# A contiguous copy of the strided keys, and their mask carried in spare rows of the score operands, in an eight-core two-layer kernel

### What is the reference?

```python
x = x + linear_attention(layernorm(x)) + mixture_of_experts(layernorm(x))      # layer 0
xn = layernorm(x)
x = x + sparse_attn(xn) + fourier_mix(xn)                                      # layer 1

# inside sparse_attn (BLOCK = 64, GBL = 4, NEG = -10000.0)
k_str = k[:, :, :Lg].reshape(B, Hn, ns, GBL, d)[:, :, :, -1, :]                # every fourth key
v_str = v[:, :, :Lg].reshape(B, Hn, ns, GBL, d)[:, :, :, -1, :]
fk = concatenate([broadcast(k_str), fk_loc], axis=-2)
fv = concatenate([broadcast(v_str), fv_loc], axis=-2)
w = einsum('bhnqd,bhnkd->bhnqk', fq, fk) * scale + concatenate([mstr, mloc], axis=-1)
o1 = einsum('bhnqk,bhnkd->bhnqd', softmax(w), fv)
```

### What was edited?

The key buffers get 128 more columns (KC = TOK + NG), which hold a contiguous copy of the own strided keys; the A and S steps read those. The copy of head group 0 is made by GpSimd and DVE, that of the others by a second subtraction on GpSimd for each key piece, and the DMAs that spread the keys carry 768 columns of 26 rows where they carried 640 of 32. The mask matmul of the own-strided S step goes. In its place rows 28 to 31 and 60 to 63 of the strided keys hold, for each of the eight blocks, 0 or MASK (later keys) or FAR (keys of the same block), built once by a matmul of two small tables on TensorE and copied by ScalarE; the queries get a 1 in the row of their block through the matmul that already adds the maximum. The strided keys of a query's own block are thus dropped from the own-strided part, and the local values and their column of ones are scaled by 2 at every fourth key. The two memsets of key buffers 1 and 2 become two SBUF-to-SBUF DMA copies of buffer 0, which now wait for one expert more, and DVE, GpSimd and SyncE wait for the first of them.

```diff
+KC = TOK + NG
-        KE = GH * TOK // (2 * HF)
+        KE = GH * KC // (2 * HF)
...
-                    n = TOK if g else PIECES[0][1][2]
+                    n = KC if g else PIECES[0][1][2]
                     for r in range(GH):
-                        rows = slice(32 * r, 32 * r + 32)
+                        rows = slice(32 * r, 32 * r + KM)
...
-            sp.wait_ge(kz_clear, 1)
+            sp.wait_ge(rows_ready, 1)
+            sp.wait_ge(h_ps, 2 * E + 2 * KE)
+            sp.dma_start(kz[1].bitcast(F32), kz0[:, :, :].bitcast(F32)).then_inc(kz_copied, 16)
+            sp.wait_ge(kz_copied, 16)
             wk.run(layer1, EARLY_STEPS)
-            sp.wait_ge(kz_clear, 2)
+            sp.dma_start(kz[2].bitcast(F32), kz[1].bitcast(F32)).then_inc(kz_copied, 16)
+            sp.wait_ge(kz_copied, 2 * 16)
...                                              # ScalarE: values, and the mask rows of the keys
-                                            .rearrange("p (j h e) -> p j h e", h=NH, e=HD), ACT.Copy)
+                                            .rearrange("p (j h e) -> p j h e", h=NH, e=HD), ACT.Identity,
+                                            scale=twice[:, 1:2] if lo else 1.0)
...
+                    if c == 1 and e == 1:
+                        act.wait_ge(rank_ps, 1)
+                        act.wait_ge(kz_clear, 1)
+                        for r in range(GH):
+                            last = S.activation(kz0[:, r, TOK:KC], bank[6][:, 0:P], ACT.Copy)
+                        last.then_inc(rows_ready, 1)
...                                              # GpSimd
+                    if side == "K" and lo < OWN:
+                        at = every(lo, hi)
+                        if g:
+                            G_.tensor_tensor(ks[:, g % 2, strided(lo, hi)], halves[0][:, at], halves[1][:, at].bitcast(F32),
+                                             ALU.subtract)
...
-            pool.wait_ge(h_ps, 2 * E + 2 * KE)
-            link(G_.memset(kz[1].bitcast(F32), 0.0))
-            link(G_.memset(kz[2].bitcast(F32), 0.0))
-            pool.sem_inc(kz_clear, 1)
             wk.run(layer1, EARLY_STEPS)
             root(slice(*CHUNKS[1]), 4)
+            pool.wait_ge(qk_ready, 2)
+            pool.wait_ge(kz_copied, 16)
+            for r in range(GH):
+                rows = slice(32 * r, 32 * r + KM)
+                G_.tensor_copy(kz0[rows, r, strided(lo, hi)], ks[rows, 0, every(lo, hi)]).then_inc(strided_ready, 1)
+                pool.wait_ge(strided_ready, r + 1)
...                                              # DVE, the last key piece of group 0
+                        for dst, at in ((strided(lo, hi), every(lo, hi)), (slice(lo, hi), slice(0, n))):
+                            last = V.scalar_tensor_tensor(out=kz[0][rows, r, dst], in0=bank[wk.misc()][rows, at],
...                                              # TensorE, A step
+                        pe.wait_ge(strided_ready, 2 * n + 2)
-                    mm(first[:, 0, :, :], q, k[:, two, ST - 1:OWN:ST], True, False, skip_group_check=True)
+                    mm(first[:, 0, :, :], q, k[:, two, TOK:KC], True, False, skip_group_check=True)
...                                              # TensorE, S step
-                        keys = slice(ST - 1, OWN, ST) if part == "own" else slice(OWN, TOK)
+                        keys = slice(TOK, KC) if part == "own" else slice(OWN, TOK)
                         for m, r in enumerate(two):
-                            last = mm(o[:, pair(m)], k[:, r, keys], q, m == 0, part == "other", skip_group_check=True)
-                        if part == "own":
-                            last = mm(o.rearrange("p (m k) -> p m k", m=2), identr[:, :],
-                                      mstr_r[:, pair(p)].unsqueeze(1).broadcast_to([P, 2, PW]), False, True,
-                                      skip_group_check=True)
+                            last = mm(o[:, pair(m)], k[:, r, keys], q, m == 0, True, skip_group_check=True)
```

More of the change, by code:

```diff
@@ L236, in build @@
         mask1 = sb("mask1", [P, NO, KW])
-        mstr, mloc = sb("mstr", [P, OWN]), sb("mloc", [P, P])
-        mstr_r, mloc_r = sb("mstr_r", [P, OWN], F32R), sb("mloc_r", [P, P], F32R)
+        mloc, mloc_r = sb("mloc", [P, P]), sb("mloc_r", [P, P], F32R)
+        rank, pick, twice = sb("rank", [P, P]), sb("pick", [P, P]), sb("twice", [P, 2])
         vall = sb("vaug", [P, (2 + NO) * NH * (HD + 1) + 32 - HD - 1])
@@ L245, in build @@
         hp = [hp01[:, u, :] for u in range(2)] + [W1s[:, 2 * KE + u, :] for u in range(2)]
-        qs, ks, qm = sb("qs", [P, HG, OWN], F32R), sb("ks", [P, 2, TOK], F32R), sb("qm", [P, 2, PW], F32R)
-        kz0 = sb("kz", [P, GH, TOK], F32R)
+        qs, ks, qm = sb("qs", [P, HG, OWN], F32R), sb("ks", [P, 2, KC], F32R), sb("qm", [P, 2, PW], F32R)
+        kz0 = sb("kz", [P, GH, KC], F32R)
         kz12 = W1s[:, 0:2 * KE, :].rearrange("p e n -> p (e n)").rearrange("p (k r c) -> p k r c", k=2, r=GH)
@@ L269, in build @@
         g_const, mask_ready, warm_ready = sem("g_const"), sem("mask_ready"), sem("warm_ready")
+        rank_ready, rank_ps, rows_ready, kz_copied = sem("rank_ready"), sem("rank_ps"), sem("rows_ready"), sem("kz_copied")
+        twice_ready, strided_ready = sem("twice_ready"), sem("strided_ready")
         var_ready, root_ready = sem("var_ready"), sem("root_ready")
@@ L306, in sub, with strided, every @@
             return slice((t - CHUNKS[c][0]) * P, (t - CHUNKS[c][0] + 1) * P)
+        def strided(lo, hi):
+            return slice(TOK + lo // ST, TOK + min(hi, OWN) // ST)
+        def every(lo, hi):
+            return slice(ST - 1, min(hi, OWN) - lo, ST)
         def converted(piece):
@@ L408, in layer1 @@
                     at = 0
+                    act.wait_ge(twice_ready, 2)
                     for lo, hi in V_SLOTS[i]:
@@ L516, in _ @@
                         act.wait_ge(mask_ready, 1)
-                        S.activation(mstr_r[:, :], mstr[:, :], ACT.Copy)
                         S.activation(mloc_r[:, :], mloc[:, :], ACT.Copy).then_inc(identr_ready, 1)
@@ L581, in masks_transposed @@
             def masks_transposed():
-                G_.memset(mstr[:, :], 0.0)
+                G_.memset(rank[:, :], 0.0)
+                G_.memset(pick[:, :], 0.0)
                 link(G_.memset(mloc[:, :], 0.0))
-                G_.affine_select(out=mstr[:, :], in_=mstr[:, :], compare_op=ALU.is_ge, fill=MASK,
-                                 base=-(ST - 1), pattern=[[1, OWN]], channel_multiplier=-ST)
+                pool.wait_ge(early_in, 16)
+                G_.tensor_copy(pick[:, 28:28 + NO], ident[:, 0:NO])
+                G_.tensor_copy(pick[:, 60:60 + NO], ident[:, NO:2 * NO])
+                link(G_.affine_select(out=rank[:, :], in_=rank[:, :], compare_op=ALU.is_ge, fill=MASK,
+                                      base=0, pattern=[[-1, 2 * NO], [0, NG // (2 * NO)]], channel_multiplier=1))
+                link(G_.affine_select(out=rank[:, :], in_=rank[:, :], compare_op=ALU.not_equal, fill=FAR,
+                                      base=0, pattern=[[-1, 2 * NO], [0, NG // (2 * NO)]], channel_multiplier=1))
+                pool.sem_inc(rank_ready, 1)
                 link(G_.affine_select(out=mloc[:, :], in_=mloc[:, :], compare_op=ALU.is_ge, fill=MASK,
@@ L594, in clear @@
             def clear():
-                G_.memset(nm[:, :, :, :, :].bitcast(F32), 0.0)
+                link(G_.memset(nm[:, :, :, :, :].bitcast(F32), 0.0))
+                for half in range(2):
+                    for k in range(PAIRS):
+                        for t in range(2):
+                            block = 28 + 2 * t + half
+                            last = G_.memset(nm[64 * half:64 * half + 64, k, t, k, block:block + 1].bitcast(F32), 1.0)
+                    link(last)
                 G_.memset(vall[:, (2 + NO) * NH * (HD + 1):], 0.0)
-                G_.memset(vaug[:, :, :, HD:HD + 1], 1.0).then_inc(mask_ready, 1)
+                G_.memset(vaug[:, 0:2, :, HD:HD + 1], 1.0)
+                pool.wait_ge(twice_ready, 2)
+                link(G_.tensor_copy(vaug[:, 2:, :, HD], twice[:, 1:2].unsqueeze(2).broadcast_to([P, NO, NH])))
+                pool.sem_inc(mask_ready, 1)
             def masks_clear():
@@ L638, in layer1 @@
                     dst = qs[:, g, lo:hi] if side == "Q" else ks[:, g % 2, lo:hi]
+                    if side == "K" and lo < OWN:
[3 more added lines that the diff above has]
+                                             ALU.subtract)
                     G_.tensor_tensor(dst, halves[0], halves[1].bitcast(F32), ALU.subtract).then_inc(qk_ready, 1)
             wk = Walk()
-            pool.wait_ge(h_ps, 2 * E + 2 * KE)
-            link(G_.memset(kz[1].bitcast(F32), 0.0))
-            link(G_.memset(kz[2].bitcast(F32), 0.0))
-            pool.sem_inc(kz_clear, 1)
             wk.run(layer1, EARLY_STEPS)
             root(slice(*CHUNKS[1]), 4)
+            side, lo, hi = PIECES[0][1]
```

(19 more changed lines are left out.)

### What did one profiled run look like?

The page is one execution under the profiler, slowest core; times in us unless marked ns, Lnnn a source line. Parts: engine busy times, 40 slices in busy tenths (PEclk is TensorE's granted clock), DMA queues, the critical chain, the costliest instruction groups (busy, mean ns, idle before and its releaser), DMA issues.

```text
span 169.9 us, 3095 instructions; the slowest of 8 cores (165.3 to 169.9 us)
## 1 busy us (share of the span) xinstructions
PE 154.6 (91%) x1100; PEld 128.6 (76%) x1100; DVE 101.2 (60%) x337; ACT 83.3 (49%) x171; POOL 43.7 (26%) x55
## 2 busy tenths in 40 slices
PE   6956997599999999998996989999999999999982
PEld 5745986578899999888964977777778686867741
DVE  0374379964646467788564897757575748475020
ACT  3116635143433753424835484656565754555740
POOL 8222145302348730290322162030210020000000
PEclk9999599659999999999999699999999999999997
DMA  5999910000000000000010004000003000000001
GB/s 77 270 304 296 354 52 6 0 0 0 2 4 0 0 0 4 0 0 2 4 48 0 0 21 117 21 0 4 0 2 77 6 0 0 0 4 0 4 0 62
DMA packets 3107, 7.39 MB, mean 43 GB/s; under 512 B 522, under 2 KB 1172, under 8 KB 2964
## 3 DMA queue, kind: packets, MB, share of 16 engines
q1 hardware_dynamic: 2784, 6.78, 13.6%
q10 hardware_dynamic: 308, 0.41, 0.8%
HBM read 5.75 MB, written 0.26 MB: 35 GB/s over the span
## 4 chain that ended last, share of the span: by engine, by line
PE 75%; DVE 10%; DMA 7%; ACT 3%; issue 2%; SPq 1%; DVEq 0%
PE banks L919 73%; DMA experts<-experts_dram 7%; DVE junk L864 2%; DVE xn L675 1%; PE banks L1108 1%; DVE z L745 1%; ACT experts L420 1%; DVE zs L740 1%; DVE actT L790 1%; DVE gt L719 1%; DVE gt L728 1%; DVE x_tok L901 0%; DVE nm L873 0%; DVE nm L875 0%; ACT W1s L377 0%
## 5 line engine op out<-in xcount | busy, mean ns | idle before, releaser
L864 DVE CUSTOM_DVE_ANT_0 junk<-banks,mask 128x384 f32<-128x384 f32 x64 | 32.7, 554 | 10.2 <-PE banks L919 9.6
L919 PE MATMUL banks<-xh,W1s 128*128 128x384 f32 (+1 forms) x128 | 34.3, 342 | 3.1 <-DVE actT L790 3.1
L488 ACT ACTIVATE sil<-banks,pack 128x384 f32<-128x384 f32 (+1 forms) x32 | 16.6, 526 | 23.7 <-PE banks L919 23.7
L420 ACT ACTIVATE experts<-banks 128x512 f32<-128x512 f32 x32 | 19.0, 598 | 18.6 <-PE banks L919 18.6
L919 PEld LDWEIGHTS banks<-xh,W1s 128*128 128x128 f32 x128 | 24.3, 205 | 3.7 <-issue 3.5
L790 DVE SCALAR_TENSOR_TENSOR actT<-banks,pack,sil 128x384 f32<-128x384 f32 (+1 forms) x32 | 17.1, 549 | 9.5 <-ACT sil L488 9.2
L919 PE MATMUL banks<-xl,W1s 128*128 128x384 f32 (+1 forms) x64 | 21.1, 329 | 0.0
L919 PE MATMUL banks<-experts,actT 128*128 128x128 f32 x160 | 20.5, 276 | 0.0
L919 PEld LDWEIGHTS banks<-experts,actT 128*128 128x128 f32 x160 | 19.7, 192 | 1.0 <-issue 0.3
L919 PE MATMUL banks<-experts,vaug 128*32 128x128 f32 (+1 forms) x256 | 15.4, 335 | 0.3 <-ACT experts L420 0.2
L777 DVE SCALAR_TENSOR_TENSOR x_tok<-banks,w,x_tok 128x128 f32<-128x128 f32 x40 | 11.8, 345 | 5.4 <-PE banks L919 4.8
(11 more groups left out here) (183 smaller groups left out, 250.2 us busy)
## 6 DMA issues: line engine op xcount, KB each, us to landing
experts<-experts_dram SPq DMA_DIRECT2D x8, 384.0 KB, 12.9
pack<-pack_dram SPq DMA_DIRECT2D x1, 1028.0 KB, 15.7
W1s<-ks SPq DMA_DIRECT2D x8, 80.0 KB, 2.1
pack<-pack_dram SPq DMA_DIRECT2D x1, 594.5 KB, 10.0
x_tok<-x_dram SPq DMA_DIRECT2D x1, 320.0 KB, 6.5
rcount<-rcount_dram ACTq DMA_DIRECT2D x1, 320.0 KB, 9.7
kz<-ks SPq DMA_DIRECT2D x4, 80.0 KB, 2.1
out_dram<-x_tok SPq DMA_DIRECT2D x2, 128.0 KB, 1.7
```

The lines of the kernel that those rows point to most:

```text
L420: S.activation(pT[:, n % 8, :], bank[score_bank(n)[0]], ACT.Exp, bias=e_["otherm"] if PARTS[i // 2] == "other" else 0.0).then_inc(p_ready, 1)
L488: S.activation(sil[:, u % 2, 0:n], bank[2 * (u % 2)][:, 0:n], ACT.Silu, bias=b1[:, j, e:e + 1]).then_inc(sil_ready, 1)
L864: V.tensor_tensor_reduce(junk[:, 2 * (n % 2) + m, :].rearrange("p (k n) -> p k n", k=3), scores[:, :, m * P:(m + 1) * P], mask1[:, tile, : ...
L919: return pe.matmul(o, l, r_, start=first, stop=last, **k)
```

### What were the times without the change?

| what | value |
|---|---|
| time, median of 3 runs | 172.33 us (171.7 to 184.94) |
| the profiled execution | 171.66 us, span of its slowest core 169.9 us (core 1; others from 165.3) |
| PE / DVE / ACT / POOL busy, share of the span | 91% / 60% / 49% / 26% |
| chain that ended last, by engine | PE 75%, DVE 10%, DMA 7%, ACT 3% |
| from 100 us on, PEld waited for ACT's exponentials (L420) | 6.3 us in 24 waits, longest 0.4 us |
| from 100 us on, PEld waited for the maxima (DVE, L864) | 2.8 us in 7 waits |
| the two memsets of W1s that clear the key buffers (POOL, L643 and L644) | 2.23 us each, at 72.02 and 74.31 us |
| copy of the first key piece into its buffer (DMA, L345) | four DMAs, 2.42 us, from 85.39 us |
| the last key piece written on DVE (L842) | four instructions, 2.02 us, from 92.05 us |
| first A step's matmuls | from 93.48 us |

### What happened to the run time?

Change in run time: -5.8%.

The kernel after takes 0.9415 of the time before, with a 95% interval of 0.9259 to 0.9572; of the 172.63 us median before that is 162.5 us (159.8 to 165.2). The ratio counts as fast only the runs within 1.5% of the fastest of their kernel, which are two of the four after (161.97 and 163.1 us); the middle of all four is 164.55 us (161.97 to 167.34).

The account below looks back on a forecast made before the run. The prediction took TensorE's stream as the limit in the second layer's units. Gains of about 5.3 us less 0.7 added made about -4.6 us, some 167.5 us; it forecast 167.3 us, range 163.8 to 170.6.

Parts of the forecast that it names:

- the sum of the gains: In the second layer's units: mask matmuls 1.8, strided weight loads 2 and strided moving reads 1.5, about 5.3 us, up to 9.
- Half of the mask matmuls count: Own-strided S steps, two per unit, 0.23 us each: little of the first eight returns, all of the second eight, 1.8 us.
- The strided weights, 2 us: Second own pair of each unit: 0.25 us of its 0.59 is the strided weight load; eight pairs give 2 us.
- The strided moving read, counted at 1.5 us: A steps: reading strided keys costs little to perhaps 0.1 us each, 0 to 3 us over 32 steps, counted as 1.5.
- The memsets' removal, counted at nothing: Key buffers: no gain counted; the replacing DMA copies run beside other work from about 75 to 94 us, GpSimd mostly idle.
- The price, 0.7 us: Added: eight DVE instructions instead of four before the first A step, some 0.4 us; mask rows and table matmul, perhaps 0.3.

### Why was the prediction wrong in size?

Direction and the mechanism in the second layer were right. The gain was summed at 4.6 us (from 172.33 that is 167.7; the forecast was 167.3, range 163.8 to 170.6), and it is 10.1 by the ratio of the times (162.5 us, 159.8 to 165.2) and 7.3 by the stretches of the traces that the cores share. The step that failed is the sum of the gains: the end of two GpSimd memsets was put at nothing and gave 1.32 us, and the strided moving read was put at 1.5 us for all 32 A steps (the matmuls that score the queries for their row maxima) and gave 2.2 us in 21 of them. The main cause of the result: in the second layer, where TensorE's stream is the limit, three costs on that stream went away. With each put back alone, the stretch from the first to the eighth of that layer's eight units (a group of heads and two query tiles each), 46.81 us after the change, grew by 2.20 us (strided moving read), 1.74 us (strided weights) and 1.79 us (mask matmul); with all three it was 52.75 us, against 52.87 before, and the whole kernel with these and the memsets put back took 1.006 of the time before. Outside the units, the memsets put back alone made the experts 1.32 us longer, as before.

- **Half of the mask matmuls count: right.** The prediction took 1.8 us for the second own-strided step of each unit (scores against every fourth of the core's own keys) and next to nothing for the first, since the P step behind the first (the multiplication by the values) waits for an exponential. Putting the matmul back into all of them cost 1.79 us in seven units, and the time from the first own pair to the P step was 0.85 us with it and 0.84 without. The line of the P step in the kernel after shows the wait: 0.23 us idle, ended by ScalarE.
- **The strided weights, 2 us: right.** Read from one pair of score matmuls that took 0.59 us against 0.29 for a contiguous one, at 0.25 us in each of eight units; put back alone it cost 1.74 us in seven, 0.25 each. The weight loads themselves show it. From the view of the key buffer's tile, weight loads, ns min/median/max, before and after:

```profile
L919 PEld LDWEIGHTS banks<-qm,kz x64: 186/192/333, 101.7 to 161.9; 128*128 128x128 f32 x64
```

```profile
L971 PEld LDWEIGHTS banks<-qm,kz x64: 186/189/193, 97.6 to 152.1; 128*128 128x128 f32 x64
```

  Of these 64 loads 16 took 307 to 333 ns before and the other 48 186 to 192; after, none took over 193. The Trainium skill, page "Advanced Engine Details and Errata", section "SBUF Cachelines", says that accesses which each fall in another 16-byte line pay a penalty; keys four 4-byte words apart do so, and the trace's 307 to 333 against 186 to 193 ns agree.
- **The strided moving read, counted at 1.5 us: too small.** The prediction had the row that prices it (an A step of three matmuls at 0.47 us), allowed up to 0.1 us for each, and then took half, because a pair of S matmuls with their loads also cost 0.15 us a matmul. Contiguous, the A step takes 0.36 us: the strided read cost 0.105 us, all of what was allowed. The comparison was wrong: the cadence should have been held against a stream of matmuls whose operands are all contiguous. The experts' matmuls of 256 columns start 0.12 us apart in the trace of before (two from 74.17 to 74.42), which is also the A step's cadence after the change.

```profile
74.17 0.40 PE L919 MATMUL banks<-xh,W1s 128*128 128x256 f32 x2
74.42 0.28 PE L919 MATMUL banks<-xl,W1s 128*128 128x256 f32 x1
```

  21 A steps in the units' stretch gave 2.2 us, where 32 were counted at 1.5.
- **The memsets' removal, counted at nothing: wrong.** The prediction looked at the DMA copies that replaced them and noted that GpSimd is mostly idle; what the memsets held up is in none of its terms. While the second memset of 128 x 2560 words ran, DVE's normalisation stood: three instructions that take 0.34 us each elsewhere took 2.15, 1.96 and 0.33, TensorE waited 0.93 us for them, and the experts lost 1.32 us. With the memsets put back, the stretch of 9.39 us was 10.71 again, as before. The trace of before showed it: 2.47 us for three TENSOR_SCALARs at 74.47, beside the memset from 74.31 to 76.54, and 0.60 us for two of them later. All five on core 1, ns min/median/max:

```profile
L675 DVE TENSOR_SCALAR xn<-x_tok,moments,ln x5: 329/345/2149, 74.5 to 88.2; 128x128 f32<-128x128 f32 x5
```

  The Trainium skill, page "SBUF — State Buffer", section "Who interferes with whom", says that a tensor_scalar in a two-port mode and a GpSimd instruction exclude each other for a whole instruction; if this one ran in such a mode, which no run shows, the wait is what that rule leads one to expect, and the trace agrees with its 2.15 against 0.34 us.
- **The clock at the boundary of the layers: not foreseen, and worth little in sum.** TensorE's granted clock falls to 1.2 GHz for a while around the start of the second layer in both kernels. Before, it fell ahead of the last key piece on five of eight cores, and the stretch up to that piece took 11.2 to 11.7 us there against 10.53 on the others; after, it fell later on all eight. Core 4 in both kernels: stretch, us, busy PE, PEld, DVE, ACT, POOL, clock, DMA share, GB/s.

```profile
83.00:87.00 4.00, 4.00 (x17) 3.09 (x18) 1.92 (x9) 0.59 (x2) 0.70 (x1) 0.78 0.18 49
87.00:91.00 4.00, 2.83 (x8) 1.44 (x7) 0.90 (x2) 2.37 (x5) 1.00 (x1) 0.50 0.00 0
```

```profile
80.00:84.00 4.00, 4.00 (x22) 2.85 (x21) 3.06 (x13) 1.17 (x3) 2.63 (x6) 1.00 0.12 32
84.00:88.00 4.00, 2.55 (x11) 1.37 (x10) 1.19 (x5) 2.73 (x6) 1.00 (x1) 0.95 0.87 256
```

  Level 0.50 is 1.2 GHz. After the change most of the low clock lies, on five of the eight cores, in the way from the first maximum to the first unit's numerators. Cores 6 and 4 of the kernel after, over that way (same columns), wait equally long for the key copies, and differ in the clock, 0.84 and 0.98, and by 0.85 us:

```profile
89.55:106.62 17.07, 15.84 (x111) 13.23 (x112) 13.28 (x50) 10.74 (x21) 6.00 (x10) 0.84 0.16 38
90.30:106.52 16.22, 14.41 (x112) 11.27 (x113) 13.19 (x50) 10.60 (x22) 5.93 (x10) 0.98 0.17 40
```

  So what is gained ahead of the last key piece (0.88 us by the medians) is mostly spent behind it: from the last silu to the first unit's numerators the cores take 30.63 us before and 30.54 after, in the mean. Over the kernels measured, 30 of 32 cores without the memsets took 10.52 to 10.54 us up to the last key piece, and 6 of 20 with them (leaving out the four cores that ran at 0.81). So where the clock falls goes with the memsets, and the 0.93 us in which TensorE stands still for the normalisation lie ahead of the fall; that this gap brings the fall forward is argued, not shown.
- **The price, 0.7 us: about right, with one wait not seen.** Eight DVE instructions for the last key piece instead of four (2.73 us instead of 2.02) put the first maximum 0.36 us later by the medians, and the table's matmul with its four copies cost 0.2 (silu 15 to 23, with ScalarE's old copy put back, 12.05 us against 11.84 before). On the way to the first unit's numerators, where faster A steps should have gained, 0.35 was lost by the medians, partly to the low clock and partly to a new wait: TensorE waits there 0.6 to 1.3 us for the key copies on the eight cores, and did not before. Core 7, at the same clock as core 4, waits 1.1 us instead of 0.6 and takes 16.74 us instead of 16.22. The waits of TensorE in the kernel after, core 1 from 90 to 155 us (total us, times, longest):

```profile
PE banks L971 <- ACT experts L437: 2.0, 8, 0.5
PE banks L971 <- DMA W1s<-ks: 0.8, 1, 0.8
```

- **Why 10.1 and not 7.3.** The time is that of the slowest core, and which core that is depends mostly on its first 50 us, which differ by 4.6 us from core to core in the execution profiled before and by 6.1 in the one after. The mean span of all cores fell by 8.0 us between these two, and the middle of all four runs after lies 8.1 us below the time before (164.55 against 172.63); the 10.1 goes by the two shorter of the four. The interval of the ratio, 7.4 to 12.8 us, includes the 8. What sets the start of a core was not studied.

### What carries over to other kernels?

Where TensorE's stream is the limit, price every operand's stride by itself, moving and stationary, from the cadence between starts, and hold it against a contiguous operand of the same columns; here the two strided reads gave 3.9 us and the removed matmuls 1.8 in seven units. Before work on an idle engine is called free, look for instructions of other engines that grow while it runs: the same instruction at 2.15 and 0.34 us in one trace is the sign. A matmul that stands ahead of a wait is worth only what it exceeds the wait by, and that can be read before the change is made: here the exponential ended 0.09 us ahead of the P step that needed it.

### What did the hardware show that was not expected?

A GpSimd memset of 128 x 2560 words (2.23 us) held a DVE tensor_scalar of 128 x 128 until it ended (2.15 us instead of 0.34), while scalar_tensor_tensors with an operand in PSUM kept their time beside it (0.61 us for two). A moving read of 256 columns at a distance of four words cost 0.105 us more than a contiguous one (2.20 us over 21), and a strided weight load of 128 columns took 307 to 333 ns instead of 186 to 193. An SBUF-to-SBUF copy of 1536 KB took 7.0 us from issue to landing.
